# Layer-norm statistics of two interleaved tiles per instruction in a four-layer graph network

### Which function is being tuned?

```python
def _layernorm(x, axis=-1, eps=1e-05):
    m = jnp.mean(x, axis=axis, keepdims=True)
    v = jnp.var(x, axis=axis, keepdims=True)
    return (x - m) / jnp.sqrt(v + eps)
...
x = _layernorm(x + _L0_gnn_ref(x, ...))
x = _layernorm(x + _L1_gnn_ref(x, ...))
x = _layernorm(x + _L2_gnn_ref(x, ...))
x = _layernorm(x + _L3_gnn_ref(x, ...))   # the last layer has a layer norm inside, with gamma and beta
```

### What does the change do?

`bn_stats` reads 256 elements, of two row tiles in turn: element 0 of the first tile, element 0 of the second, element 1 of the first, and so on. Its even half is then the first tile and its odd half the second, so one instruction gives count, mean and summed squared deviation of both whole rows. `mean` is a copy of a column of the statistics and `var` one `tensor_scalar`; the shift is made with -1.0 in place of -0.5.

```diff
-        stats = sb("stats", [P, 3 * K, 6])
-        gap, spread, gap2, shift = (sb(n, [P, 3 * K]) for n in ("gap", "spread", "gap2", "shift"))
+        stats = sb("stats", [P, 3 * K, 3])
+        shift = sb("shift", [P, 3 * K])
...
         def ln_stats(dve, buf, at):
-            for k, tile in enumerate(tiles(buf)):
-                dve.bn_stats(stats[:, at * K + k, :], tile)
+            for k in range(0, K, 2):
+                two = buf[:, k * P:(k + 2) * P].rearrange("p (k f) -> p f k", k=2)
+                dve.bn_stats(stats[:, at * K + k:at * K + k + 2, :].rearrange("p k s -> p (k s)"), two)
 
         def ln_means(dve, n, u):
-            dve.tensor_tensor(gap[:, 0:n], stats[:, 0:n, 1], stats[:, 0:n, 4], ALU.subtract)
-            dve.scalar_tensor_tensor(spread[:, 0:n], stats[:, 0:n, 2], D * EPS, stats[:, 0:n, 5], ALU.add, ALU.add)
-            dve.tensor_tensor(mean2[u % 2][:, 0:n], stats[:, 0:n, 1], stats[:, 0:n, 4], ALU.add)
-
-        def ln_gap_squared(dve, n):
-            dve.scalar_tensor_tensor(gap2[:, 0:n], gap[:, 0:n], 0.25, gap[:, 0:n], ALU.mult, ALU.mult)
-
-        def ln_sum(dve, n, u):
-            return dve.scalar_tensor_tensor(var[u % 2][:, 0:n], spread[:, 0:n], 1.0 / D, gap2[:, 0:n], ALU.mult,
-                                            ALU.add)
+            dve.tensor_copy(mean[u % 2][:, 0:n], stats[:, 0:n, 1])
+
+        def ln_spread(dve, n, u):
+            return dve.tensor_scalar(var[u % 2][:, 0:n], stats[:, 0:n, 2], 1.0 / D, EPS, ALU.mult, ALU.add)
 
         def ln_variance(dve, n, u):
             dve.drain()
             ln_means(dve, n, u)
-            dve.drain()
-            ln_gap_squared(dve, n)
-            dve.drain()
-            return ln_sum(dve, n, u)
+            return ln_spread(dve, n, u)
...
# pass_nodes_a
                         ln_means(dve, 2 * K, u)
+                        ln_spread(dve, 2 * K, u)
                         dve.wait_ge(rstd_ready, t + 1)
                         ln_shift(dve, 2 * K, u, 1).then_inc(shift_ready, 1)
-                        ln_gap_squared(dve, 2 * K)
                         ln_apply(dve, x1[(u - 1) % 4], x[(u - 1) % 4], 0, u, 1)
                         dve.drain()
-                        ln_sum(dve, 2 * K, u)
...
# pass_nodes_b
                         ln_newton_4(dve, 3 * K)
-                        ln_gap_squared(dve, 3 * K)
-                        dve.drain()
-                        ln_newton_5(dve, 3 * K, u)
-                        ln_sum(dve, 3 * K, u).then_inc(dve_step, 1)
+                        ln_spread(dve, 3 * K, u)
+                        dve.drain()
+                        ln_newton_5(dve, 3 * K, u).then_inc(dve_step, 1)
```

More of the change, by code:

```diff
@@ L214, in build @@
         gate = [sb(f"gate{i}", [P, K]) for i in range(2)]
-        stats = sb("stats", [P, 3 * K, 6])
-        gap, spread, gap2, shift = (sb(n, [P, 3 * K]) for n in ("gap", "spread", "gap2", "shift"))
+        stats = sb("stats", [P, 3 * K, 3])
+        shift = sb("shift", [P, 3 * K])
         root, inverse_root, square, product, factor = (
             sb(n, [P, 3 * K]) for n in ("root", "inverse_root", "square", "product", "factor"))
-        mean2, var, rstd = ([sb(f"{n}{i}", [P, 3 * K]) for i in range(2)] for n in ("mean2", "var", "rstd"))
+        mean, var, rstd = ([sb(f"{n}{i}", [P, 3 * K]) for i in range(2)] for n in ("mean", "var", "rstd"))
         max_run = [sb(f"max_run{i}", [P, G + 1]) for i in range(2)]
@@ L316, in _ @@
                     for i in range(2):
-                        dve.memset(mean2[i][:], 0.0)
+                        dve.memset(mean[i][:], 0.0)
                         dve.memset(var[i][:], 1.0)
@@ L485, in ln_shift @@
         def ln_shift(dve, n, u, ago=2):
-            made = dve.scalar_tensor_tensor(shift[:, 0:n], mean2[(u - ago) % 2][:, 0:n], -0.5,
+            made = dve.scalar_tensor_tensor(shift[:, 0:n], mean[(u - ago) % 2][:, 0:n], -1.0,
                                             rstd[(u - ago + 1) % 2][:, 0:n], ALU.mult, ALU.mult)
@@ L1318, in pass_l3 @@
             xs, attr, d3, goes_on, d3_late, d3t, d3b, y4, y5, res = (new(4) for _ in range(10))
-            xst, attrt, m1, total, degree, mean, h, n4 = (new(2) for _ in range(8))
+            xst, attrt, m1, total, degree, average, h, n4 = (new(2) for _ in range(8))
             ones, scaled, count = (new(1)[0] for _ in range(3))
@@ L1395, in body @@
                         ln_newton_4(dve, 2 * K)
-                        dve.tensor_tensor(mean[u % 2], total[u % 2], count, ALU.mult)
+                        dve.tensor_tensor(average[u % 2], total[u % 2], count, ALU.mult)
                         dve.drain()
@@ L1415, in body @@
                         pe.matmul(b_u[:], w["upd1x"][:], d3t[(u - 4) % 4], start=True, stop=False)
-                        pe.matmul(b_u[:], w["upd1a"][:], mean[(u - 1) % 2], start=False, stop=True).then_inc(u_out, 1)
+                        pe.matmul(b_u[:], w["upd1a"][:], average[(u - 1) % 2], start=False, stop=True).then_inc(u_out, 1)
                         pe.wait_ge(attr_free, t + 1)
```

### Where does the old version spend its time?

One profiled execution on the slowest core, in us unless ns is written; L12 is line 12 of the kernel. 1 busy time (PEld: TensorE's weight loads), 2 busy tenths in 40 slices (PEclk: granted clock), 3 DMA queues, 4 the chain that ended last, 5 costly groups with the idle time before them and its releaser, 6 DMA issues. The chain is left out here.

```text
span 5599.0 us, 89897 instructions
## 1 busy us (share of the span) xinstructions
PE 3944.3 (70%) x18389; PEld 2631.2 (47%) x18389; DVE 4425.9 (79%) x14808; ACT 2958.7 (53%) x6497; POOL 4081.6 (73%) x4313
## 2 busy tenths in 40 slices
PE   3666666666577777776666788888888886655556
PEld 3666666644333333355555555555555553323333
DVE  6777777877799999974444699898999988866679
ACT  2555555533355555542222488788888874433334
POOL 5777777757757777567777688887888877777763
PEclk9888888888888888887776899999999997777778
DMA  3777777657423333013333244444444423333330
GB/s 126 252 246 253 251 252 247 225 189 223 148 84 97 103 104 101 30 40 55 56 54 55 52 138 152 151 156 150 155 152 152 156 75 94 103 93 95 95 88 21
DMA packets 511891, 737.49 MB, mean 132 GB/s; under 512 B 98010, under 2 KB 225895, under 8 KB 511833
## 3 DMA queue, kind: packets, MB, share of 16 engines
q1 hardware_dynamic: 427160, 613.05, 33.3%
q0 software_dynamic: 84672, 123.90, 9.0%
HBM read 367.81 MB, written 360.69 MB: 130 GB/s over the span
## 5 line engine op out<-in xcount | busy, mean ns | idle before, releaser
L508 PE MATMUL bank<-ident,arena 128*128 128x128 f32 (+1 forms) x4848 | 825.5, 318 | 1399.6 <-POOLq L644 585.2
L501 ACT ACTIVATE arena<-arena,shift,rstd 128x128 f32<-128x128 f32 x3236 | 1324.6, 485 | 347.6 <-DVE shift L486 342.5
L508 PEld LDWEIGHTS bank<-ident,arena 128*128 128x128 f32 (+1 forms) x4848 | 638.2, 161 | 1639.3 <-issue 1557.4
L608 POOL DMA_INDIRECT arena<-state,index_now x784 | 939.6, 1199 | 304.1 <-issue 210.5
L433 DVE BATCH_NORM_STATS2 stats<-arena 128x6 f32<-128x128 f32 x5124 | 1050.9, 274 | 58.2 <-ACT arena L788 44.3
L460 POOL TENSOR_TENSOR rstd<-var,half_neg 128x8 f32<-128x8 f32 (+1 forms) x320 | 465.2, 1454 | 273.6 <-DVE var L446 158.3
L754 POOL DMA_INDIRECT arena<-in_x_dram,index_now x392 | 424.1, 1082 | 238.7 <-POOL index_now L749 171.1
L623 POOL DMA_INDIRECT state<-arena,put_now x392 | 422.8, 1079 | 114.8 <-issue 109.3
L868 POOL TENSOR_TENSOR arena<-arena,n_gamma 128x512 f32<-128x512 f32 x212 | 271.9, 1283 | 265.1 <-DVE var L446 252.2
L632 POOL DMA_INDIRECT readout<-arena,add_now x196 | 334.2, 1705 | 75.1 <-issue 56.1
L494 POOL TENSOR_SCALAR arena<-arena,rstd,shift 128x128 f32<-128x128 f32 x848 | 369.2, 452 | 13.2 <-issue 13.2
(11 more groups left out here) (226 smaller groups left out, 9760.7 us busy)
## 6 DMA issues: line engine op xcount, KB each, us to landing
state<-arena SPq DMA_DIRECT2D x588, 256.0 KB, 3.1
readout<-arena SPq DMA_DIRECT2D x198, 256.0 KB, 2.3
arena<-in_x_dram SPq DMA_DIRECT2D x196, 256.0 KB, 2.8
arena<-readout SPq DMA_DIRECT2D x196, 256.0 KB, 2.7
arena<-state SPq DMA_DIRECT2D x196, 256.0 KB, 2.9
out_dram<-arena SPq DMA_DIRECT2D x196, 256.0 KB, 3.1
arena<-goes_on SPq DMA_DIRECT2D x98, 256.0 KB, 4.0
x_at_src<-arena SPq DMA_DIRECT2D x98, 128.0 KB
```

Source lines behind the costliest of these rows:

```text
L501: last = act.activation(tiles(to)[k], tiles(of)[k], ACT.Identity, bias=shift[:, c:c + 1], scale=rstd[(u - ago + 1) % 2][:, c:c + 1])
L508: last = pe.transpose(to[0:width, k * P:(k + 1) * P], of[:, k * width:(k + 1) * width], ident[:])
L608: pool.indirect_dma_start(out=ring[(u + 2) % 4][:, k * P:(k + 1) * P], out_offset=None, in_=table, in_offset=bass.IndirectOffsetOnAxis(ap= ...
```

### How long did it take before?

| | |
|---|---|
| time, median of 3 runs | 5596.77 us (5596.2 to 5598.63) |
| span of the profiled execution | 5599.0 us |
| VectorE (DVE) busy | 4425.9 us, 79% |
| GpSimd (POOL) busy | 4081.6 us, 73% |
| TensorE (PE) busy | 3944.3 us, 70% |
| ScalarE (ACT) busy | 2958.7 us, 53% |
| `bn_stats` (L433), 5124 instructions | 1050.9 us busy, mean 274 ns |

### What was expected?

The engine ending each pass's step was taken as the bound: VectorE in `pass_nodes_b` and `pass_l1`, POOL's gathers in `pass_l3`. Savings of 106, 30, 0 and perhaps 9 us sum to 145 us, giving 5450 us, range 5370 to 5600.

### Did it help?

Faster: a run takes 2.4% less time than it did.

The changed kernel takes 5461.69 us (median of 4 runs, 5459.36 to 5461.81) against 5596.49 us for the kernel before beside it: a ratio of 0.9757, 95% interval 0.9745 to 0.9768, or 135 us less. The forecast was 5450 us.

The account below looks back on a forecast made before the run.

Parts of the forecast that it names:

- `pass_nodes_b`: VectorE's end of step there: only `rstd` would wait for POOL's add; 0.5 us saved in each of 212 steps, 106 us.
- `pass_l1`: VectorE's throughout: half of 0.9 us from first join to end of `var`, plus 0.1 us of statistics; 0.5 x 60 = 30 us.
- the half I took off: In `pass_l1`, half of the 0.9 us from the first join to the end of `var` was to go.
- `pass_nodes_a`: Gives nothing, since VectorE waits 0.59 us for POOL's `rstd` after its statistics.
- `pass_l0` and `pass_l3`: Perhaps 9 us from `pass_l0` and the tail of `pass_l3`, where POOL's gathers set the pace.
- The danger: Hopping tiles halves the statistics' read rate or worse: about 6150 us at 0.9 us a pair; slower by over 0.2%: chance 0.15.

### Why was the prediction right?

The kernel became 135 us faster (5596.49 to 5461.69 us; 5450 was forecast, within 5370 to 5600), and the main cause is the shorter tail, the small instructions behind the statistics: with the old statistics instructions and only the new tail, the joining of the halves left out, it took 5504.04 us, 93 us less than before, and with the new statistics and all the old small instructions behind them 5568.73 us, 29 us less. The two together bring 13 us more than their sum. Half the gain falls in `pass_nodes_b` (1469.2 to 1400.8 us), and most of the rest in `pass_l1` (914.4 to 873.2). The terms of the sum, one by one:

- `pass_nodes_b`, forecast 0.5 us a step and 106 us, measured 0.32 us and 68. The mechanism was right: VectorE's small instructions are held by POOL's 1.27 us add; with shorter statistics `product`, a step of the reciprocal root, would get ahead of it, and what counts is what stands behind. The step that was mis-sized is that only `rstd`, the root's last step, would wait for the add. The copy of the means, a new instruction, is held instead, 1.04 us on the mean, and `factor`, `var`, `rstd` and two drains stand behind it; POOL waits 0.86 us after its add instead of 1.21, 0.35 us less. The forecast also knew nothing of a second hold: in every fourth step `shift`, the first instruction of VectorE's step, is held by POOL's multiply until ScalarE, which waits for it too, ends the step, and that step fell by only 0.21 us (7.06 to 6.84). Three runs show that it is the hold. With the copy left out of that pass, `factor` was held in its place and the time fell by only 42 us, to 5419.65. With POOL's add moved ahead of its four short instructions it fell by 150 us, to 5312.16. The same move in the kernel before brought 120 us, to 5476.43.
- `pass_l1`, forecast 30 us, measured 41. VectorE does set that pass, but more of the tail went than the half I took off: from the first small instruction to the end of `var` it was 0.91 us and is 0.26, and the statistics went from 0.86 to 0.75 us. The step fell by 0.70 us (15.112 to 14.412), and there are 60.
- `pass_nodes_a`, forecast nothing, measured 16 us. I read only the wait in the middle of VectorE's step, 0.59 us for POOL's `rstd`, and it did absorb the shorter statistics. Behind that wait two small instructions had gone too, and there VectorE's last add and ScalarE's last activation ended within 0.04 us of each other (705.23 and 705.27 us in the trace before). From `shift`, which follows the wait, to the next step 2.46 us became 2.39, while the 2.74 us ahead of `shift` stayed. With those two instructions put back it was 2.46 again, and the pass returned from 1043.3 to 1058.0 us. That it was VectorE's step signal that came last before is inferred from this, not seen in a wait.
- `pass_l0` and `pass_l3`, forecast 9 us together, measured 13.6, of which 11.7 came with the new tail alone.
- The danger, a slow read because every element hops 512 bytes, did not come: 0.35 us an instruction, under the 0.37 estimated from contiguous rows, and with the two tiles read straight on instead, which leaves out the statistics of single rows, the kernel took 5459.71 us, the same. The Trainium skill, Advanced Engine Details and Errata, section SBUF Cachelines, says that an access to another 16-byte line each time is penalised; in this instruction with fp32 the runs show hardly any (1.39 us for four without the hop, 1.41 with it).

The total came within 12 us by luck, because the errors were of opposite sign: 38 us too much in `pass_nodes_b`, 11, 16 and 5 us too little elsewhere.

The Trainium skill, SBUF — State Buffer, section Who interferes with whom, says that a VectorE instruction with two inputs in SBUF contends with a GpSimd instruction that reads SBUF, that a copy or a `tensor_scalar` in its two-port mode contends with GpSimd too, that the one to issue first blocks the other for its whole instruction, and that a VectorE instruction with at most one SBUF input, outside that mode, does not contend. The trace agrees: `product` took 1.33 us, the copy 1.33 and `factor` 1.17 beside POOL's add, and four statistics, with one input, 1.42 us beside that add against 1.41 beside POOL's four short instructions. In which mode the copy and `factor` ran no run shows.

### What carries over to other kernels?

Where VectorE ends a step and GpSimd works beside it, look for tiny VectorE instructions that last a microsecond and see which GpSimd instruction ends with them; what counts is then the number of instructions and drains behind that end, and moving the long GpSimd instruction to where VectorE takes statistics was worth more here (150 us) than the change itself (135 us). Two rows interleaved through the access pattern give full statistics of both in one instruction at no cost for the hop, and the greater part of the saving is the joining that falls away. A wait in the middle of an engine's step absorbs only what stands ahead of it: count what stands behind the wait too. And look at several steps in a row: here every fourth was longer, for a hold of its own.

### What was not expected of the hardware?

A copy of 12 numbers a partition, read with a step of three, took 1.33 us beside GpSimd's add and 0.16 us, on the mean, in the kernel with the old statistics and the new tail, where nothing stood in its way. And the one whose record begins first does not always go first: the copy's record began at 3805.60 us and GpSimd's at 3805.63, and the copy waited; `shift` began at 3807.73 and GpSimd's multiply at 3807.76, and `shift` was done in 0.17 us. In the step shown `product` slipped in between two GpSimd instructions that follow closely: it ended at 3805.68, after the last of four short GpSimd instructions ended at 3805.66, and the next VectorE instruction was held again.
